# A DLRM tower on one core: combined_t laid out by quad, slot and batch

**Profile.** The page is one execution under the profiler, slowest core; times in us unless marked ns, Lnnn a source line. Parts: engine busy times, 40 slices in busy tenths (PEclk is TensorE's granted clock), DMA queues, the critical chain, the costliest instruction groups (busy, mean ns, idle before and its releaser), DMA issues.

```text
span 139.7 us, 1982 instructions
## 1 busy us (share of the span) xinstructions
PE 108.3 (78%) x639; PEld 91.5 (65%) x639; DVE 79.6 (57%) x226; ACT 89.3 (64%) x210; POOL 80.8 (58%) x83
## 2 busy tenths in 40 slices
PE   5709974796895989663999999799989889899400
PEld 5607654584583879543789977599868679798200
DVE  6064648959757966798207966029962168851200
ACT  4060527989949998997517997749995669921000
POOL 4787787878877897877877777777772000000000
PEclk9965899999999999999599999999999999999975
DMA  3897675766894479211112221442111000000000
GB/s 73 225 221 215 174 215 148 211 196 180 208 294 142 128 214 267 91 52 43 52 42 56 56 56 55 42 53 63 55 50 33 0 0 5 0 0 0 0 0 0
DMA packets 7262, 13.69 MB, mean 98 GB/s; under 512 B 2366, under 2 KB 3134, under 8 KB 7252
## 3 DMA queue, kind: packets, MB, share of 16 engines
q1 hardware_dynamic: 4820, 8.58, 22.4%
q0 software_dynamic: 2432, 4.99, 14.2%
HBM read 13.56 MB, written 0.00 MB: 97 GB/s over the span
## 4 chain that ended last, share of the span: by engine, by line
PE 39%; DMA 21%; ACT 17%; issue 8%; DVE 6%; SPq 2%; ACTq 0%; DVEq 0%
DMA arrivals<-tbl 21%; PE dot_span L628 14%; ACT pairs L432 10%; PE h_bank L568 5%; PE h_bank L572 5%; PE h_bank L569 5%; DVE pairs L282 4%; PE slot_bank L607 3%; ACT combined_t L421 3%; PE h_bank L592 1%; PE h_bank L594 1%; ACT table_hi L369 1%; PE ht_bank L688 1%; DVE table_lo L470 1%; SPq L302 1%
## 5 line engine op out<-in xcount | busy, mean ns | idle before, releaser
L356 POOL DMA_INDIRECT gathered<-tbl,idx x76 | 80.0, 1052 | 24.1 <-issue 22.9
L282 DVE COPY pairs<-dot_span 27x56 f32<-27x56 f32 (+1 forms) x128 | 31.0, 242 | 17.8 <-PE dot_span L628 15.9
L432 ACT ACTIVATE pairs<-dot_span 27x56 f32<-27x56 f32 (+1 forms) x128 | 32.7, 256 | 6.5 <-PE dot_span L628 4.8
L628 PE MATMUL dot_span<-combined_t 128*128 128x104 f32 x256 | 31.4, 276 | 3.0 <-DVE pairs L282 1.3
L628 PEld LDWEIGHTS dot_span<-combined_t 128*128 128x128 f32 x256 | 29.8, 192 | 5.0 <-DVE pairs L282 3.9
L421 ACT ACTIVATE combined_t<-slot_bank 128x512 f32<-128x512 f32 (+2 forms) x24 | 20.5, 897 | 5.0 <-PE slot_bank L607 4.8
L486 DVE TENSOR_SCALAR one_hot<-arrivals,row_numbers 125x512 fp32r<-125x512 int32 x49 | 20.2, 481 | 3.2 <-DMA arrivals<-hot_ids 3.2
L592 PE MATMUL h_bank<-one_hot,table_hi 125*128 125x512 f32 x32 | 14.5, 452 | 5.8 <-DVE table_lo L470 4.3
L470 DVE TENSOR_TENSOR table_lo<-arrivals,table_hi 125x1024 fp32r<-125x1024 f32 (+1 forms) x8 | 8.7, 1098 | 11.9 <-ACT table_hi L369 9.2
L568 PE MATMUL h_bank<-w_hi,pairs_hi 128*128 128x512 f32 (+1 forms) x28 | 11.5, 411 | 5.1 <-issue 3.7
L592 PE MATMUL ht_bank<-one_hot,table_hi 125*128 125x512 f32 x24 | 10.0, 415 | 5.8 <-ACT one_hot L386 5.5
(11 more groups left out here) (70 smaller groups left out, 117.2 us busy)
## 6 DMA issues: line engine op xcount, KB each, us to landing
arrivals<-tbl SPq DMA_DIRECT2D x7, 448.0 KB
arrivals<-w_pairs SPq DMA_DIRECT2D x7, 256.0 KB, 4.7
arrivals<-hot_ids SPq DMA_DIRECT2D x7, 250.0 KB
gathered<-tbl,idx POOLq DMA_INDIRECT x76, 3.6
w_sb<-w SPq DMA_DIRECT2D x1, 512.0 KB, 5.8
arrivals<-tbl SPq DMA_DIRECT2D x7, 52.0 KB
x_t<-dense_t SPq DMA_DIRECT2D x1, 256.0 KB, 11.3
arrivals<-w_dense SPq DMA_DIRECT2D x1, 256.0 KB, 7.8
```

The lines of the kernel that those rows point to most:

```text
L282: last = copy(dst, src)
L356: pool.indirect_dma_start(gathered[:, t % GATHER_RING, n, :], None, tables[GATHERED[n]], bass.IndirectOffsetOnAxis(ap=idx[:, at:at + 1], a ...
L432: move_dots(lambda d, a: act.activation(d, a, ACT.Copy), i, m, (2, 3)).then_inc(moved_act, 1)
L628: last = pe.matmul(dot_spans[n % 2][:, at:at + QUADS * COLS], combined_t[:, i, k].rearrange("p j s -> p (j s)"), combined_t[:, i, k, :, 1: ...
```

**Old kernel.**

- time, median of 3: 144.75 us (144.38 to 146.44)
- span of the profiled execution: 139.7 us (its own time is among the three above)
- PE busy: 108.3 us, 78%
- ACT busy: 89.3 us, 64%
- DVE busy: 79.6 us, 57%
- POOL busy: 80.8 us, 58%
- DMA arrivals from tables, share of the chain: 21%

**Reference program.**

```python
e = jnp.stack([tbl_0[ids[:, 0]], ..., tbl_25[ids[:, 25]]], axis=1)
combined = jnp.concatenate([e, r_dense_x[:, None, :]], axis=1)
z = jnp.einsum('bfd,bgd->bfg', combined, combined)[:, _TRIU_I, _TRIU_J]
h = jnp.concatenate([z.reshape(z.shape[0], -1), r_dense_x], axis=1)
h = jnp.maximum(h @ W_top1 + b_top1, 0.0)
h = jnp.maximum(h @ W_top2 + b_top2, 0.0)
y = h @ W_top3
```

**Modification.** The two middle axes and the last of combined_t trade places: from [tile, row in quad, quad, slot] to [tile, quad, slot, row in quad]. Every write and read of it is re-indexed; values, steps and waits stay. An eviction's innermost run over k now has a stride of 4 bytes instead of 512, and the weights and moving columns of a dots matmul have a stride of 128 bytes from slot to slot instead of 4.

```diff
-        combined_t = sb("combined_t", [P, TILES, QUAD, QUADS, QUAD])
+        combined_t = sb("combined_t", [P, TILES, QUADS, QUAD, QUAD])
...
         def hot_slot(i):
 
-            return combined_t[:, :, :, :, i].rearrange("p t k j -> p t j k")
+            return combined_t[:, :, :, i, :]
...
-                    act.activation(combined_t[:, i, :, :, lo:hi].rearrange("p k j g -> p g j k"),
+                    act.activation(combined_t[:, i, :, lo:hi, :].rearrange("p j g k -> p g j k"),
                                    slot_banks[n % 2][:, 0:g * P].rearrange("p (g j k) -> p g j k", g=g, j=QUADS),
                                    ACT.Copy).then_inc(slots_filled, 1)
...
-            dve.memset(combined_t[:, :, :, :, SLOTS:QUAD], 0.0).then_inc(pads_done, 1)
+            dve.memset(combined_t[:, :, :, SLOTS:QUAD, :], 0.0).then_inc(pads_done, 1)
...
                         last = pe.matmul(dot_spans[n % 2][:, at:at + QUADS * COLS],
-                                         combined_t[:, i, k].rearrange("p j s -> p (j s)"),
-                                         combined_t[:, i, k, :, 1:SLOTS],
+                                         combined_t[:, i, :, :, k].rearrange("p j s -> p (j s)"),
+                                         combined_t[:, i, :, 1:SLOTS, k],
                                          start=True, stop=True)
```

**Predicted.** From the first dots at 50.6 us TensorE was taken to fill the time, dots being 14.1% of the chain and evictions 2.8%. Sum: 144.75 - 1.7 - 0.5, with strided reads at 0, gives 142.5 us; range 140.5 to 156 us.

**After the run.** The changed kernel took 167.9 us (median of 4, 167.06 to 168.67) against 144.56 us (143.51 to 146.44): a ratio of 1.17, 95% interval 1.163 to 1.177, some 23 us slower. In all runs on record an execution's time is 1.8 to 1.9 us above its span. The trace of before, with a span of 139.7 us, is then of an execution of about 141.5 us (an estimate from these numbers), quicker than the four times here and not one of the three given above with the profile. So the spans of the two traces differ by more than the times do, 166.8 against 139.7 us.

What follows compares the result with a forecast made beforehand.

Steps and rivals of the forecast that it cites:

- I think that a strided read at half their pace would still keep up, and put the cost at 0: TensorE's dots: strided reads at half the pace of 512-column fp32r matmuls (0.43 ns a column) fit within 1.1 ns; cost 0.
- no slack: Dots spans: TensorE (4.14 us for two) and VectorE's copies (4.12 us) are even, so the end pays nearly all read cost.
- The other side named in the prediction, 164 us,: TensorE's dots: strided reads pay a factor of 1.8, 16 spans grow 1.6 us each, some 22 us; no separate chance given.
- The gain, 2.2 us.: ScalarE's evictions into combined_t: 1.7 us off their 3.9 us on the chain, plus 0.5 us for the last early hot slots.
- the 0.45 us that were forecast: Each large eviction of 512 elements loses about 0.45 us, from 1080 ns with broken writes toward 597 ns in one run.

**Why the prediction was wrong.**

**The cause.** The kernel became slower because TensorE now reads both operands of the dots (the matmuls that multiply the 27 vectors of a row with one another) with each float in a different 16 bytes of SBUF. One of their profile records takes 253 ns where it took 119 to 129; the 256 of them make 64.9 us of TensorE time in place of 31.4. The proof is what happens when only the reads are put back: with weights and moving columns unbroken and the new, faster evictions kept, a span of 16 records is back at 2.00 us from 4.0, and the kernel takes 146.4 and 145.5 us in two sets of runs, level with the kernel before (146.0 and 144.5 us beside it), where the change took 167.9. With the stride cut to 8 bytes the reads are nearly free too (124 ns a record, 143.9 us); with 16 bytes the loss is almost all there (238 ns, 164.9 us).

**The step that failed: "I think that a strided read at half their pace would still keep up, and put the cost at 0".** It took the pace of unbroken fp32r columns, 0.43 ns each, doubled it to about 0.86 ns, and found it below the 1.1 ns a column of the fp32 dots. Two things were off. A strided element costs some 1.75 ns, four times that pace and not twice: strided moving columns alone gave 183 ns for 104 (150.5 us for the kernel), strided weights alone 222 ns for 128 (median 159.7 us). (The 1.75 ns are these records over their elements, if the strided read fills the record.) And the step weighed the moving columns only, while the weight load, with more elements, turned out the dearer of the two: 103 ns over the unbroken record against 64. Together they cost 134 ns a record, since they overlap in part. The term was 256 times 134 ns, 34 us of TensorE time, where the sum had 0.

**Where the prediction was right, no slack.** It said that nothing would hide a slower read, as TensorE and the two copying engines each needed about 2.05 us for a span. The four stretches of dots, one a tile, grew by 32.0 us together, of the 33.5 us added to the records. What the end then got back, 4.9 us, came mostly from a wait of 3.68 us ahead of layer 1 of tile 0 that shrank to 0.89 us, and from the first dots starting 1.6 us earlier. So the spans of the two traces differ by 27.1 us. The medians differ by 23.3 us, as the trace of before, with a span of 139.7 us, is of an execution of some 141.5 us, quicker than its four times (143.51 to 146.44).

**The other side named in the prediction, 164 us,** took the factor of ScalarE's strided writes, 1.8, over to TensorE's reads, and so 1.6 us more a span. That strided reads would slow TensorE was right. The sum wasn't: 16 spans at 1.6 us are 25.6 us and not 22, no reason is given for the difference, and with 25.6 the time would have been 168.2 us. That this lies so near to 167.9 is in part luck, as the factor was borrowed from another engine's writes, and two differences cancel: the measured factor was 253/129 = 1.96, 2.1 us a span (33.5/16), and the end got some of it back. The range ended at 156 us, below even the 164. No row of before priced such a read, and the one strided access with a price, the write, had nearly doubled the time of its instruction. That was the best evidence at hand, and an argument from the pace of another kind of matmul was put above it.

**The gain, 2.2 us.** Its size per instruction was right: evictions of 512 elements went from 1080 to 593 ns, within 0.04 us of the 0.45 us that were forecast, and ScalarE's busy time fell from 89.3 to 78.5 us. Whether the end gets it stays open. With the faster evictions alone, the medians were 1.00 and 1.01 of the kernel before in two sets of runs. The lowest executions were quicker, 141.2 against 144.8 us and 141.1 against 142.4, but the profiled execution of the kernel before was about as quick as those, some 141.5 us. With the 8-byte stride, which has the same fast evictions and nearly free reads, the ratio was 0.994 (0.985 to 1.003). One of the traces shows what can take a gain away: the dots of tile 2 started 1.4 us earlier than before, and then TensorE stood 4.36 us for gathered rows of the last tile, which GpSimd issues one every 1.25 us whatever ScalarE does; behind the wait the clock was granted at 0.50, and 32 dots took 5.28 us in place of 3.82. A share of the chain of waits says what the end stood behind, and not what comes back when it shrinks: the next chain, here the gathers, may lie right below. Both traces of this kernel had such a wait and a clock of 0.92, while the trace of before had none and 0.945. But the timed executions of the kernel before in the same sets were granted 0.90 to 0.95, and one kernel's executions scatter by 5 to 7.5 us in a set, so how much of the missing gain is the gathers' stays open.

**The clock isn't the cause.** It fell from 0.945 to 0.834 on average, and a span of strided dots took about 4.0 us both where 1.00 was granted and where 0.50 was. With one operand strided it stayed at 1.00 through the dots while the records took 183 or 222 ns. It comes on top: layer 2, run in part at 0.50 behind the dots, took 9.1 us in place of 5.7.

**What to carry to other kernels.**

A layout is paid for on both sides: an evicted element is written once, but here each of the 128 slots of a dots matmul is read in the weights and most again in the moving columns, and twice over, as fp32 runs in two records. Put the broken run on the side that has slack, and keep at least two floats in each 16 bytes for TensorE, for the weights above all; here this was tried with an even step of 8 bytes only. Where a change swaps a known cost for a read that no row prices, take the worst price seen on the same memory into the range, or look at how the instruction's time depends on it before the layout is turned around.

**What the runs showed of the hardware.**

- TensorE's fp32 reads from SBUF (104 moving columns and 128 weights a record): 118 to 124 ns a record unbroken or at 8 bytes, 238 ns at 16 bytes, 253 ns at 128 bytes.
- Strided moving columns alone took 183 ns for 104, strided weights alone 222 ns for 128, about 1.75 ns an element each if the strided read fills the record, and both together 253 ns, more than the dearer alone. The Trainium skill's page "TensorE: Matmul & The Clock Gate" (section "Step-by-step: what each phase is for") gives the two operands a read port each, independent of one another. An overlap in part fits that; the 31 ns on top of the dearer read don't, and no run here tells where the two reads meet.
- The strided dots ran at the same pace at a granted clock of 0.50 as at 1.00 (about 4.0 us a span), so their pace isn't set by TensorE's own clock. Unbroken dots do depend on it: 32 of them took 3.8 us at 1.00, and 6.32 us where the clock was 0.50 for the first 4 us.
- TensorE had no idle time in the strided dots by the profile, and yet the granted clock fell to 0.50 in them (137.60 to 145.60 us); with only one operand strided, equally busy, it stayed at 1.00. A busy TensorE in the page is no sign that the full clock will be granted.
